# A recommender tower on one core: the loop over four-group bodies written out as one program of sixteen groups

## The chip, the core and the metric

The kernel runs on one core of one Trainium2 chip. The metric is the device time of one execution in microseconds (us). Five engines work side by side, each on its own instruction stream: TensorE (PE, with its weight loads shown as PEld), VectorE (DVE), ScalarE (ACT), GpSimd (POOL), and SyncE (SP), which here only issues DMAs. They meet through semaphores: an instruction may wait until a semaphore has reached a value, and adds to one when it is done.

## The reference

For each of 512 samples, 40 embedding rows of 16 numbers are gathered from 40 tables and stacked to `e`. Three layers then cross the running tensor with `e`, and a small network reads their sums:

```
e = stack([tbl_m[ids[:, m]] for m in range(40)], axis=1)          # 512 x 40 x 16
x = e
for k in (k0, k1, k2):                                            # 128 x 40 x 40, then 128 x 128 x 40 twice
    x = einsum('bhd,bmd,ohm->bod', x, e, k)                       # 512 x 128 x 16
    z.append(sum(x, axis=-1))
h = concatenate(z + [dense_ctx], axis=1)                          # 512 x 400
h = relu(h @ W_top1 + b_top1); h = relu(h @ W_top2 + b_top2); y = h @ W_top3
```

## The kernel before

A token is one pair of sample and embedding column. The 8192 tokens are taken in 16 groups of 512 (`NG = 16`), a group in 4 tiles of 128 tokens (`TPG`). The first layer works on whole groups, the second on tiles; of the third only the sum over the 16 columns is wanted, so each tile leaves small sums in `G`, and one long product ends the kernel, followed by the small network.

**The second layer, a tile.** TensorE makes ten blocks `Y` of 512 columns (L515 to L517, three matmuls each, since the factors are split into a high and a low part). Each block holds four of the 40 fields. `OWNER = "ADAADAADAD"` says who empties it, multiplying each field's 128 columns by that token's own `xtok`: ScalarE the six A blocks, into `scaled` (L318, four instructions a block), VectorE the four D blocks, into a running sum `chain` (L427, four instructions a block). GpSimd adds three of ScalarE's blocks up in `fold` (L257, three additions a tile), and VectorE merges everything into `x2` (L392, four steps a tile, for the tile before). A last pair of matmuls (L491) and a copy (L286) leave the tile's sums in `G`.

**The first layer, for the next group, inside the tiles of this one.** GpSimd computes ten lists of row numbers for the group after next (L216) and gathers its embeddings by ten indirect DMAs (L220): four behind the folds of tile 0, three behind those of tile 1 and three behind those of tile 2. SyncE waits for the gather (`spread`, L185), writes the gathered rows by six DMAs to `scratch` in device memory (L188), waits for them, and reads them back as `A3` (L191) and as seven shifted copies `pairs` (L196), four at once and the others as buffers come free. VectorE multiplies each copy by `A3` (`prod`, L359), seven products a group; three are split into a high part (ScalarE, L280) and a low one (VectorE, L366); TensorE turns the seven into `X1` (L475 to L481), which becomes the operand of the next group's second layer. `position` fixes behind which block each of these steps stands; the first product stands behind block 6 of tile 0. VectorE works in order, so while it waits there for the copies to land it empties no `Y` block.

**The loop.** `over_groups` wraps each engine's stream. With `GPB = 4` the body holds four groups; the hardware loop runs it three times with a register `u`, and then the same body stands once more, written out with `u = 3` (`last`). In the looped bodies a wait value such as `NCH * T + c + 1` depends on `u`, so the engine's sequencer computes it with register instructions; in the last body each such value is a number. Groups 0 to 11 run in the loop, groups 12 to 15 in the written-out body. Gathers for groups 14 and 15 are issued in groups 12 and 13; groups 14 and 15 gather nothing.

```
with eng.Fori(0, BODIES - 1) as u:
    body(u, False)
body(BODIES - 1, True)
```

Of the kernel before, what the change touches and what calls it, by code (L numbers as in the profile page):

```python
# [7 lines left out]
NG = B // GS  # L8
FQ = P // GS
GF = M // FQ  # L10
GPB = 4
BODIES = NG // GPB
TPG = GROUP // P
SB = P // D
HB = SB // 2
# [29 lines left out]
def position(step):  # L45
    if step == "xtok":
        return XTOK_AT
    if step in X1_LAG:
        return position(f"l0_{NC0 - 1}") + X1_LAG[step]
    kind, c = step[:-1], int(step[-1])  # L50
    if kind in ("l0_", "prod"):
        return int(PROD_AT + PROD_APART * c) + (L0_LAG if kind == "l0_" else 0)
    return int(PROD_AT + PROD_APART * c) + SPLIT_LAG[kind]
def prep_steps():
    names = ["xtok"]
    for kind, n in (("prod", NC0), ("ph", NS), ("pl", NS), ("l0_", NC0)):
        names += [f"{kind}{c}" for c in range(n)]
    names += X1_LAG
    return sorted(names, key=position)
def rank(c):  # L60
    return OWNER[:c + 1].count(OWNER[c])
def chunk(u, slot, c):
    k = NC0 * (slot + 1) + c
    return GPB * NC0 * u + k, k % NR, GPB * NC0 // NR * u + k // NR
def split(u, slot, c):
    k = NS * (slot + 1) + c
    number = NC0 * (GPB * u + slot + 1) + c
    free = number - NH + 1 if c >= NH else number - NC0 + NS - NH + 1 if slot >= 0 else None
    return GPB * NS * u + k, k % NH, free
def build(nc, ids, first_row, table, k0a, k0b, k1, k2, ctxT, w1, w1c, b1, w2, b2, w3, ident_in, mask_in,  # L70
# [7 lines left out]
    with ctx:  # L78
# [81 lines left out]
            "out_ready", "stored")]  # L160
        block = ctx.enter_context(nc.Block())
        def over_groups(eng, body):
            with eng.Fori(0, BODIES - 1) as u:
                body(u, False)
            body(BODIES - 1, True)
        def steps_at(slot, last, p):
            return [] if last and slot == GPB - 1 else [n for n in prep_steps() if position(n) == p]
        @block.sync
        def _(sp):
# [10 lines left out]
            def spread(u, slot):  # L180
                g, par = u * GPB + slot + 1, (slot + 1) % 2
                def rows(first, step):
                    return bass.AP(scratch.tensor, (par * ROLLS + first) * GROUP,
                                   [[GROUP, M], [step * GROUP, KC], [1, GROUP]])
                sp.wait_ge(s_gather[par], 16 * GF * (GPB // 2 * u + (slot + 1) // 2 + 1))  # L185
                for r in range(ROLLS // GF):
                    q = r % FQ
                    sp.dma_start(scratch[par, r * GF:(r + 1) * GF, :].rearrange("f (b d) -> b f d", d=D),  # L188
                                 x0g[par][q * GS:(q + 1) * GS, :, :]).then_inc(s_scratch, 16)
                sp.wait_ge(s_scratch, 16 * (ROLLS // GF) * (g + 1))  # L190
                sp.dma_start(A3[par][0:PR, :], rows(0, 0)).then_inc(s_a3, 16)  # L191
                for c in range(NC0):
                    n, buf, _ = chunk(u, slot, c)
                    if slot >= 0 or c >= NR:
                        sp.wait_ge(s_l0, n - NR + 1)
                    sp.dma_start(pairs[buf][0:PR, :], rows(KC * c, 1)).then_inc(s_roll[buf], 16)  # L196
            spread(0, -1)
            sp.dma_start(k2s[:, :, :], k2.rearrange("h (m o) -> h m o", o=O)).then_inc(s_k2, 16)
            def body(u, last):
                for slot in range(GPB - last):  # L200
                    spread(u, slot)
            over_groups(sp, body)
            sp.wait_ge(s_x1free, NG)
            for k in range(3):
# [9 lines left out]
        def _(pool):  # L214
# [22 lines left out]
            def body(u, last):  # L237
                for tile in range(GPB * TPG):
# [20 lines left out]
                    if gathers and j < GATHER_TILES:  # L259
                        gather(slot % 2, range(-(-GF * j // GATHER_TILES), -(-GF * (j + 1) // GATHER_TILES)))  # L260
            over_groups(pool, body)
        @block.scalar
        def _(act):
# [36 lines left out]
            def body(u, last):  # L300
                for slot in range(GPB):
                    for p in range(TPG * NCH):
# [22 lines left out]
                        if c == G_AT:  # L325
                            copy_G(T - 1)
            over_groups(act, body)
            act.wait_ge(s_k2, 16)
            act.wait_ge(s_y, NCH * NTILES)
# [275 lines left out]
```

## Time and profile before

| what | us |
|---|---|
| median of three runs | 732.16 |
| lowest and highest of them | 731.63, 733.88 |
| the profiled execution | 735.69 |
| its span, from its first to its last instruction | 733.9 |

The profile's page gives each engine's busy time in the span, and for each group of instructions its count, mean length, and the idle time just before it with what ended that. The timeline lists single instructions with their start and length in us from the span's start, and in brackets how long the engine had been idle and what released it. The view of one source line gives counts and shortest, median and longest duration in ns, with the first and the last start in us; a "q" after an engine's name marks an instruction of its sequencer (waits, register work, branches, DMA issues), during which the engine itself may be working or idle.

### The profile page before, as it was taken

The numbers are of one execution on the slowest core, as the hardware profiler recorded it, in microseconds if no ns is written. First come the engines' busy times: TensorE is split into PE (matmuls) and PEld (weight loads), VectorE is DVE, ScalarE is ACT, GpSimd is POOL, SyncE is SP. The second block draws the span as 40 slices with busy tenths as digits, with TensorE's granted clock in tenths as the row PEclk, the third lists the DMA queues.
The fourth block names the chain that finished last, engine by engine and source line by source line (L and its number), as shares of the span: only waits on it lengthen the run. The fifth ranks groups of instructions, "written<-read, shape, count | busy, mean of one in ns | idle before, by whom it ended". The sixth has DMA issues, their size and how long they took to land.

```text
span 733.9 us, 13319 instructions
## 1 busy us (share of the span) xinstructions
PE 672.8 (92%) x2752; PEld 472.9 (64%) x2752; DVE 609.3 (83%) x1542; ACT 520.1 (71%) x1753; POOL 526.9 (72%) x443
## 2 busy tenths in 40 slices
PE   0379999999989999999999999999999999998998
PEld 0246767677666766676667767676767676773583
DVE  1649898888989898989798998989898989888290
ACT  1338777777777777778777777687778787886293
POOL 6538888998979798988789888888797874552000
PEclk9999999999999999999999999999999999997799
DMA  6361120302031212122120303031312121100000
GB/s 203 98 232 50 37 83 13 108 10 97 20 89 29 79 40 76 44 59 60 26 95 10 96 19 100 17 90 29 84 36 78 43 77 41 47 1 29 0 1 0
DMA packets 56679, 43.08 MB, mean 59 GB/s; under 512 B 37007, under 2 KB 40335, under 8 KB 56352
## 3 DMA queue, kind: packets, MB, share of 16 engines
q1 hardware_dynamic: 51488, 41.08, 18.5%
q0 software_dynamic: 5120, 1.32, 1.9%
q14 instruction: 59, 0.48, 0.2%
q8 instruction: 12, 0.20, 0.1%
HBM read 40.41 MB, written 1.97 MB: 58 GB/s over the span
## 4 chain that ended last, share of the span: by engine, by line
issue 33%; POOL 29%; PE 27%; DVE 6%; DMA 3%; SPq 1%; POOLq 1%; ACT 1%; DVEq 0%; ACTq 0%
POOL x0g L220 17%; POOL fold L257 9%; PE Y L515 5%; PE Y L517 5%; PE Y L516 5%; DVE chain L427 2%; POOL diag L247 2%; PE X L481 2%; DMA pairs<-scratch 2%; DVE pairs L359 1%; PE X L542 1%; PE X L540 1%; PE X L541 1%; DVE chain L392 1%; PE GB L491 1%
## 5 line engine op out<-in xcount | busy, mean ns | idle before, releaser
L318 ACT ACTIVATE scaled<-Y,xtok 128x128 f32<-128x128 f32 x1536 | 421.1, 380 | 107.1 <-PE Y L517 106.3
L515 PE MATMUL Y<-k1lo,x1hi 128*128 128x512 f32 x640 | 290.4, 454 | 20.1 <-DVE chain L427 18.6
L517 PE MATMUL Y<-k1hi,x1lo 128*128 128x512 f32 x640 | 253.1, 396 | 0.0
L516 PE MATMUL Y<-k1hi,x1hi 128*128 128x512 f32 x640 | 252.5, 395 | 0.0
L220 POOL DMA_INDIRECT x0g<-in_table,rows_now x160 | 221.0, 1381 | 42.2 <-issue 37.8
L427 DVE SCALAR_TENSOR_TENSOR chain<-Y,xtok,chain 128x128 f32<-128x128 f32 x768 | 213.0, 339 | 23.7 <-PE Y L517 23.7
L257 POOL TENSOR_TENSOR fold<-fold,scaled 128x512 f32<-128x512 f32 x128 | 183.8, 1436 | 12.5 <-ACT scaled L318 0.6
L515 PEld LDWEIGHTS Y<-k1lo,x1hi 128*128 128x128 f32 x640 | 120.5, 188 | 80.4 <-DVE chain L427 37.0
L516 PEld LDWEIGHTS Y<-k1hi,x1hi 128*128 128x128 f32 x640 | 121.0, 189 | 35.6 <-issue 14.4
L517 PEld LDWEIGHTS Y<-k1hi,x1lo 128*128 128x128 f32 x640 | 120.6, 188 | 30.3
L359 DVE TENSOR_TENSOR pairs<-pairs,A 120x512 f32<-120x512 f32 x112 | 108.9, 973 | 30.9 <-DMA pairs<-scratch 30.9
L257 POOL TENSOR_TENSOR fold<-scaled 128x512 f32<-128x512 f32 x64 | 84.4, 1318 | 68.7 <-ACT scaled L318 68.7
L427 DVE SCALAR_TENSOR_TENSOR chain<-Y,xtok,scaled 128x128 f32<-128x128 f32 x256 | 71.8, 342 | 5.1 <-PE Y L517 4.0
L481 PE MATMUL X<-pairs,w 120*128 120x512 f32 x128 | 65.6, 594 | 1.7 <-DVE pairs L359 1.7
L280 ACT ACTIVATE pairs_hi<-pairs 120x512 fp32r<-120x512 f32 x48 | 30.3, 632 | 47.5 <-DVE pairs L359 47.5
L392 DVE TENSOR_TENSOR chain<-chain,scaled 128x512 f32<-128x512 f32 x65 | 44.9, 691 | 7.9 <-ACT scaled L318 4.8
L475 PE MATMUL X<-pairs_lo,w0hi 120*128 120x512 f32 x48 | 22.6, 470 | 30.2 <-DVE pairs_lo L366 30.2
L392 DVE TENSOR_TENSOR chain<-chain,fold 128x512 f32<-128x512 f32 x65 | 44.3, 681 | 0.0
L366 DVE TENSOR_TENSOR pairs_lo<-pairs,pairs_hi 120x512 fp32r<-120x512 f32 x48 | 40.5, 843 | 3.0 <-ACT pairs_hi L280 3.0
L491 PE MATMUL GB<-diag,x 64*128 64x164 f32 x260 | 36.1, 354 | 6.2 <-DVE x L392 6.2
L491 PEld LDWEIGHTS GB<-diag,x 64*128 64x128 f32 x260 | 19.8, 186 | 30.3 <-issue 22.3
L247 POOL TENSOR_TENSOR diag<-xtok,mask 128x160 f32<-128x160 f32 x64 | 35.5, 555 | 2.8 <-POOL rows_now L216 1.9
(77 smaller groups left out, 460.3 us busy)
## 6 DMA issues: line engine op xcount, KB each, us to landing
pairs<-scratch SPq DMA_DIRECT2D x112, 240.0 KB
A<-scratch SPq DMA_DIRECT2D x16, 240.0 KB
k1raw<-in_k SPq DMA_DIRECT2D x1, 2560.0 KB, 10.8
x0g<-in_table,rows_now POOLq DMA_INDIRECT x160, 2.8
k2s<-in_k SPq DMA_DIRECT2D x1, 2560.0 KB, 9.2
scratch<-x0g SPq DMA_DIRECT2D x96, 20.0 KB, 1.7
pairs<-in_w SPq DMA_DIRECT2D x3, 256.0 KB, 3.0
w2s<-in_w SPq DMA_DIRECT2D x1, 512.0 KB, 3.9
```

The source lines that it names most:

```text
L220: nc.gpsimd.indirect_dma_start(x0g[buf][:, f, :], None, table, bass.IndirectOffsetOnAxis(ap=rows_now[buf][:, f:f + 1], axis=0)).then_inc(s ...
L247: nc.gpsimd.tensor_tensor(diag[tile % 2][:, 0:M, :], xtok[slot % 2][:, j, :].unsqueeze(2).to_broadcast([P, M, HB]), mask[:, :].unsqueeze(1 ...
L257: nc.gpsimd.tensor_tensor(sums[:, :], scaled[:, 1, :] if a == 2 else sums[:, :], scaled[:, a, :], ALU.add).then_inc(s_fold, 1)
L318: ins = nc.scalar.activation(scaled[:, rank(c) - 1, i * O:(i + 1) * O], Y[(NCH * tile + c) % YB][:, i * O:(i + 1) * O], ACT.Copy, scale=xt ...
L359: nc.vector.tensor_tensor(pairs[buf][0:PR, :], pairs[buf][0:PR, :], A3[par][0:PR, :], ALU.mult).then_inc(s_prod, 1)
L392: nc.vector.tensor_tensor(to, a, b, ALU.add).then_inc(s_merge, 1)
L427: nc.vector.scalar_tensor_tensor(out=chain[tile % 2][:, i * O:(i + 1) * O], in0=Y[(NCH * tile + c) % YB][:, i * O:(i + 1) * O], scalar=xto ...
L481: nc.tensor.matmul(X1[:, :], w0[:, (c - NS) * O:(c - NS + 1) * O], pairs[buf][0:PR, :], start=False, stop=(c == NC0 - 1)).then_inc(s_l0, 1)
L491: ins = nc.tensor.matmul(GB2[:, h, 0:MH * HB], x2[buf][rows, :], diag[buf][rows, :, :].rearrange("p m b -> p (m b)"), start=True, stop=True)
L515: nc.tensor.matmul(y, hi[:, tok], k1lo[:, cols], start=True, stop=False)
L516: nc.tensor.matmul(y, hi[:, tok], k1hi[:, cols], start=False, stop=False)
L517: nc.tensor.matmul(y, lo[:, tok], k1hi[:, cols], start=False, stop=True).then_inc(s_y, 1)
```

## The change

One body of sixteen groups takes the place of the loop over bodies of four. Since `u` is now the number 0 throughout, no register is left in any wait value or address; each engine's stream holds its sixteen groups one behind the other. The order of the work on each engine, its tiles, its semaphores and the values waited for are the same.

```diff
-GPB = 4
-BODIES = NG // GPB
+GPB = NG
+BODIES = 1
...
         def over_groups(eng, body):
-            with eng.Fori(0, BODIES - 1) as u:
-                body(u, False)
             body(BODIES - 1, True)
```

## Rows read from the trace of the kernel before

**Rows 1.** The profile's page: its first line, and a queue of section 3.

```profile
span 733.9 us, 13319 instructions
...
q14 instruction: 59, 0.48, 0.2%
```

**Rows 2.** Timeline of ACT: first `scaled` of groups 1 to 4, 7, 8, 11 to 14.

```profile
85.37 0.62 ACT L318 ACTIVATE scaled<-Y,xtok 128x128 f32<-128x128 f32 x2 [0.60 <-PE Y L517]
...
124.59 0.62 ACT L318 ACTIVATE scaled<-Y,xtok 128x128 f32<-128x128 f32 x2 [0.60 <-PE Y L517]
...
163.79 0.62 ACT L318 ACTIVATE scaled<-Y,xtok 128x128 f32<-128x128 f32 x2 [0.60 <-PE Y L517]
...
204.39 0.62 ACT L318 ACTIVATE scaled<-Y,xtok 128x128 f32<-128x128 f32 x2 [2.00 <-PE Y L517]
...
322.20 0.62 ACT L318 ACTIVATE scaled<-Y,xtok 128x128 f32<-128x128 f32 x2 [0.60 <-PE Y L517]
...
362.77 0.62 ACT L318 ACTIVATE scaled<-Y,xtok 128x128 f32<-128x128 f32 x2 [1.98 <-PE Y L517]
...
480.43 0.62 ACT L318 ACTIVATE scaled<-Y,xtok 128x128 f32<-128x128 f32 x2 [0.60 <-PE Y L517]
...
518.48 0.62 ACT L318 ACTIVATE scaled<-Y,xtok 128x128 f32<-128x128 f32 x2 [0.69 <-DVE chain L427]
...
557.96 0.63 ACT L318 ACTIVATE scaled<-Y,xtok 128x128 f32<-128x128 f32 x2 [0.62 <-PE Y L517]
...
596.08 0.62 ACT L318 ACTIVATE scaled<-Y,xtok 128x128 f32<-128x128 f32 x2 [0.63 <-PE Y L517]
```

**Rows 3.** View of line 163, the loop's own instructions on ACT.

```profile
L163 ACTq FUSED_REGOPS  x3: 59/59/59, 42.3 to 362.5; - x3
...
L163 ACTq COMPARE_BRANCH  x3: 40/45/45, 201.6 to 517.0; - x3
```

**Rows 4.** Timeline of DVE: first product for the next group, in groups 7, 11, 12, 13, 14.

```profile
328.82 1.59 DVE L359 TENSOR_TENSOR pairs<-pairs,A 120x512 f32<-120x512 f32 x1 [1.80 <-DMA pairs<-scratch]
...
486.64 0.69 DVE L359 TENSOR_TENSOR pairs<-pairs,A 120x512 f32<-120x512 f32 x1 [1.39 <-DMA pairs<-scratch]
...
525.36 1.53 DVE L359 TENSOR_TENSOR pairs<-pairs,A 120x512 f32<-120x512 f32 x1 [1.99 <-DMA pairs<-scratch]
...
563.90 1.02 DVE L359 TENSOR_TENSOR pairs<-pairs,A 120x512 f32<-120x512 f32 x1 [1.06 <-DMA pairs<-scratch]
...
601.30 1.75 DVE L359 TENSOR_TENSOR pairs<-pairs,A 120x512 f32<-120x512 f32 x1 [0.34 <-DMA pairs<-scratch]
```

**Rows 5.** Timeline of POOL: third fold of tile 0 in groups 7 and 13.

```profile
328.57 1.29 POOL L257 TENSOR_TENSOR fold<-fold,scaled 128x512 f32<-128x512 f32 x1
...
564.52 1.57 POOL L257 TENSOR_TENSOR fold<-fold,scaled 128x512 f32<-128x512 f32 x1
```

**Rows 6.** Timeline of POOL: eighth and ninth gather issued in groups 6 and 12.

```profile
313.71 1.43 POOL L220 DMA_INDIRECT x0g<-in_table,rows_now  x1 [0.15 <-issue]
315.44 1.46 POOL L220 DMA_INDIRECT x0g<-in_table,rows_now  x1 [0.30 <-issue]
...
549.39 1.33 POOL L220 DMA_INDIRECT x0g<-in_table,rows_now  x1 [0.15 <-issue]
551.02 0.94 POOL L220 DMA_INDIRECT x0g<-in_table,rows_now  x1 [0.30 <-issue]
```

**Rows 7.** Timeline of DVE: the merge beside the ninth gather, groups 6 and 12.

```profile
315.40 0.68 DVE L392 TENSOR_TENSOR chain<-chain,fold 128x512 f32<-128x512 f32 x1
...
551.18 0.68 DVE L392 TENSOR_TENSOR chain<-chain,fold 128x512 f32<-128x512 f32 x1
```

**Rows 8.** Timeline of SP: the issue of `A3`'s read, groups 7 and 13.

```profile
323.64 0.78 SPq L191 DMA_DIRECT2D A<-scratch  x1
...
558.90 0.77 SPq L191 DMA_DIRECT2D A<-scratch  x1
```

**Rows 9.** View of line 426, waits inside VectorE's sums (durations in ns).

```profile
L426 DVEq ALU_OP  x576: 40/40/40, 48.9 to 518.0; - x192
```

## The prediction

> **What bounds the kernel now.** The first line of the page gives the span to be divided up, 733.9 us [rows 1]; the profiled execution took 735.69 us, 3.53 more than the median of 732.16. I then read the timeline of ScalarE at the first instruction of each group [rows 2]; the differences are the lengths of the groups. Groups 1 and 2 take 39.22 and 39.20 us, group 3 takes 40.60 (163.79 to 204.39), groups 4 to 6 together 117.81 (39.27 each), group 7 40.57, groups 8 to 10 together 117.66 (39.22 each), group 11 38.05, group 12 39.48, group 13 38.12. Two things are to be seen. Groups 3 and 7, which end at the two taken branches of the loop, are 1.4 us longer than their neighbours. And apart from that there are two lengths, one near 38.1 and one near 39.2 to 39.5, with nothing between.
>
> The reason for the two lengths stands in VectorE's first product of each group [rows 4]. It is a step that always waits for a DMA, and what follows on VectorE, which empties four of ten Y blocks, is queued behind it. In group 7 its data are there at 328.82, 6.62 us after the group's start, and it ends at 330.41, 8.21 after. In group 12 it starts 6.88 after and ends 8.41 after. In groups 11, 13 and 14 it starts 6.21, 5.94 and 5.22 after and ends 6.90, 6.96 and 6.97 after. So it ends at one of two moments, about 1.3 us apart, and which one decides the length: groups 11 and 13 are the short ones, 7 and 12 long ones. What lies between the two moments is one fold on GpSimd. In group 7 GpSimd's third fold began at 328.57, 6.37 after the start and 0.25 before the product's data came; it is 1.29 long, and the product, alone 0.69, took 1.59. In group 13 the third fold began at 564.52, 6.56 after the start, when the product had already begun; there the fold was the one stretched, to 1.57 [rows 4, 5]. Whichever of the two comes first, the other waits. That makes a deadline: data before about 6.4 us in the loop, 6.5 in the written-out body, and the group costs 38.1; after it, 39.2 or more.
>
> By the lengths, of groups 1 to 10 none meets the deadline. Group 11 is the first that does, by little, and 12 misses it. Group 12's embeddings and those of group 13 were still gathered by looped code; the first data gathered by written-out code are those of group 14, which arrive in group 13, and those of group 15, which arrive in group 14. They come 5.94 and 5.22 after the start.
>
> **The change part by part.**
>
> *The branches.* Two of the three are taken. ScalarE's branch instruction itself takes 40 to 45 ns and its next instruction after a taken one, the register work of the new pass, ends the edge [rows 3]; ScalarE then stood idle for 2.00 and 1.98 us before its first block, against 0.60 in other groups and 0.69 behind the third branch, which falls through [rows 2]. All of that goes. It is worth 40.60 - 39.20 = 1.40 and 40.57 - 39.22 = 1.35 us, and about 0.2 in group 4, the rest of the disturbance: 3.0 us. The Trainium skill (Advanced Engine Details and Errata, Control Flow Timing) puts a compare-and-branch at about 108 ns; three of them on one engine would be an estimate of 0.3 us, so by that figure alone this part would be below what can be measured. The idle time of two taken edges says ten times that.
>
> *The register instructions.* They disappear with the loop: inside VectorE's sums alone 576 of 40 ns [rows 9], 23 us over twelve groups; in the written-out body waits on numbers stand in their place. I cost them at nothing by themselves: the sequencer runs ahead while the engine works on the instruction before, and group 12, written out but late with its product, was no shorter than a looped one (39.48 against 39.2). Without the cover they would be 23/12 = 1.9 us a group on VectorE. The 0.3 by which group 12 was longer is the bound on the other side: constant waits that need an instruction of their own cost up to that.
>
> *What the constants do to the transfers.* SyncE's issues and GpSimd's gathers come closer together. In group 6 (looped) the eighth gather starts 8.49 before the next group and the ninth ends 5.30 before it, 1.43 and 1.46 long; in group 12 they start 8.57 before and end 6.00 before, 1.33 and 0.94 long [rows 2, 6]. The ninth is short where it starts before VectorE's merge (551.02 against 551.18) and long where the merge came first (315.44 against 315.40) [rows 6, 7]. So the gather is done 0.70 earlier, and `A3` is asked for 0.94 after the start in group 13 instead of 1.44 in group 7 [rows 8], the products' data come 5.94 after instead of 6.62. This is the part that counts: it carries the data across the deadline. Taken from the looped groups (6.62, 6.21 and 6.88 in groups 7, 11 and 12, less 0.70) data would come 5.5 to 6.2 after the start; the two that are to be seen in written-out code came at 5.94 and 5.22. The deadline is 6.5.
>
> The Trainium skill (SBUF — State Buffer, Who interferes with whom) has the rule that a VectorE instruction with two SBUF inputs and a GpSimd instruction that reads SBUF exclude each other, the first to issue keeping the port to its end; the product and the third fold do just that. But the same section infers that such a VectorE instruction does not hold up the writing of a gather's descriptors. By that, the merge is not what shortens the ninth gather, the 0.70 us would be owed to something else in the last groups and need not come in all of them; that is the second rival below.
>
> *The sum.* Groups 1 to 13 take 596.08 - 85.37 = 510.71 us now [rows 2]. At the length of group 13, the one group whose own data and whose predecessor's instructions are written out, they take 13 x 38.12 = 495.56: 15.15 less, of which 3.0 are the branches. Group 0 is late for a cause the change leaves (its data come behind the start's large loads), groups 14 and 15 and the tail are written out already; I leave them. The profiled execution would go from 735.69 to 720.5. I allow one group that misses the deadline, since early groups have the latest data: 39.48 - 38.12 = 1.36 back. That is 13.8 us, from the median: 732.16 - 13.8 = 718.4.
>
> **The rivals.**
>
> *Half of the groups miss.* If something moves the data by half a microsecond in some groups, as fetches of code by DMA beside the writes to scratch might, six of thirteen pay 1.36: 8.2 us back, a gain of 7, 725 us. For it: 6.5 less 5.94 is a margin of only 0.6. Against: looped groups away from the branches are the same to 0.1 us.
>
> *All miss.* The ninth gather passes the merge by 0.16 us; if in steady state the merge comes first again, data come at 6.6 to 6.9 in every group and each is like group 12: 13 x 39.48 = 513.24, 2.5 more than now, 734.7 us, slower by 0.35%. It decides at 6.5 us after the group's start. Against it stand both written-out groups that gather.
>
> *Code that is run only once has to be fetched.* The queue of such transfers moved 0.48 MB in the kernel before [rows 1]; more may come. If ScalarE or VectorE stood still for it once a group for 0.5 us, 13 groups would give 6.5 back, 725; at the 1.4 of a taken edge 18 back, 736. Against it: groups 1 and 2 are run by code met for the first time, and take 39.2 like groups 8 to 10; group 13, new code too, is the shortest but one.
>
> *Only the branches.* Each group keeps its present length, and 3.0 us go: 729.2.
>
> **How the numbers follow.** This kernel's measurement can tell about 0.3%, 2.2 us. All or nearly all groups meet the deadline: 0.73 (714.5 to 722.5: none to four misses at 1.36 above 717.0, and 2.5 below that for group 0 and group 14). About half miss, or a light fetch cost: 0.13 (723 to 728). Only the branches, or ten misses: 0.05 (728 to 734, 0.02 of it below 730). All miss: 0.05, and heavy fetching: 0.02, both slower. Faster than 714.5: 0.02. So faster 0.90, same 0.03, slower 0.07. The range 714.5 to 727 leaves out less than 2 in 10.
>
> **What would show it.** Right: ScalarE's groups start 38.1 us apart from group 1 to 13, none 40.6; the first product ends 6.9 to 7.0 us after each start; the ninth gather is 0.94 long; ScalarE's idle time before a group is 0.6 throughout. Wrong: groups of 39.5 with products that start past 6.5; gaps of over 1 us on ScalarE or VectorE with nothing to wait for, at places that drift from group to group; or a third length that neither code shows now.

## The result

The changed kernel takes 723.75 us (723.45 to 724.51, four runs); the kernel before, with one more run than in the table above, 733.02. The ratio is 0.987 (0.984 to 0.990): faster by 1.3%, some 9.3 us. The profiled execution took 724.51 us, 11.2 less than that of the kernel before. In the experiments below one execution, the slowest of six of the version with two early gathers and TensorE looped (720.27 us, 1.5% above the fastest), counts as slow; without it that version's median is 713.90.

The page of the changed kernel, its first line and the chain of work that ended last, followed back from the last instruction, by engine:

```profile
span 722.7 us, 11034 instructions
...
PE 65%; DVE 21%; issue 5%; DMA 4%; SPq 2%; POOL 2%; ACT 1%; DVEq 0%; ACTq 0%
```

2285 instructions fewer are executed [rows 1]: some 3100 of the loop (register work, branches) go, and some 840 waits more stand as instructions of their own. Most of the chain now lies on TensorE and VectorE; in the kernel before it was issue 33%, GpSimd 29% and TensorE 27%.

The timeline of ScalarE at the first instruction of groups 1 to 6, 8, 9 and 14 (L316 is what L318 was; the line numbers differ from kernel to kernel):

```profile
84.66 0.63 ACT L316 ACTIVATE scaled<-Y,xtok 128x128 f32<-128x128 f32 x2 [0.62 <-PE Y L515]
...
122.80 0.63 ACT L316 ACTIVATE scaled<-Y,xtok 128x128 f32<-128x128 f32 x2 [0.62 <-PE Y L515]
...
162.28 0.62 ACT L316 ACTIVATE scaled<-Y,xtok 128x128 f32<-128x128 f32 x2 [0.62 <-PE Y L515]
...
199.44 0.62 ACT L316 ACTIVATE scaled<-Y,xtok 128x128 f32<-128x128 f32 x2 [0.63 <-PE Y L515]
...
238.92 0.63 ACT L316 ACTIVATE scaled<-Y,xtok 128x128 f32<-128x128 f32 x2 [0.62 <-PE Y L515]
...
278.40 0.62 ACT L316 ACTIVATE scaled<-Y,xtok 128x128 f32<-128x128 f32 x2 [0.62 <-PE Y L515]
...
354.63 0.63 ACT L316 ACTIVATE scaled<-Y,xtok 128x128 f32<-128x128 f32 x2 [0.62 <-PE Y L515]
...
394.09 0.63 ACT L316 ACTIVATE scaled<-Y,xtok 128x128 f32<-128x128 f32 x2 [0.35 <-PE Y L515]
...
584.66 0.62 ACT L316 ACTIVATE scaled<-Y,xtok 128x128 f32<-128x128 f32 x2 [0.63 <-PE Y L515]
```

Read against [rows 2]: no group is 40.6 long and no idle time of 2 us is left. Eight of thirteen groups are 38.1 long (1 at 38.14, 6 and 7 at 38.11 each, 9 to 12 together 152.45, 13 at 38.11). Groups 2, 4, 5 and 8 are 39.5, and group 3, with 37.16, has a length that the kernel before never showed. Groups 1 to 13 take 500.00 us instead of 510.71; the start up to group 1 is 0.7 shorter, the rest from group 14 on 0.3 longer. That is the whole difference of the spans, 11.2.

VectorE's first product in groups 2, 3, 4 and 13, on its timeline:

```profile
129.92 1.28 DVE L357 TENSOR_TENSOR pairs<-pairs,A 120x512 f32<-120x512 f32 x1 [2.24 <-DMA pairs<-scratch]
...
167.42 0.69 DVE L357 TENSOR_TENSOR pairs<-pairs,A 120x512 f32<-120x512 f32 x1 [0.25 <-DMA pairs<-scratch]
...
206.10 1.75 DVE L357 TENSOR_TENSOR pairs<-pairs,A 120x512 f32<-120x512 f32 x1 [1.77 <-DMA pairs<-scratch]
...
552.17 1.34 DVE L357 TENSOR_TENSOR pairs<-pairs,A 120x512 f32<-120x512 f32 x1 [0.74 <-DMA pairs<-scratch]
```

It starts 7.12, 5.14, 6.66 and 5.63 us after its group and ends 8.40, 5.83, 8.41 and 6.97 after, so there are three moments of ending now: ahead of the second fold, ahead of the third, and behind both. Group 3's data came just before the second fold, which began 5.15 after the start.

GpSimd's eighth and ninth gather in group 3 and in group 12:

```profile
191.47 1.33 POOL L218 DMA_INDIRECT x0g<-in_table,rows_now  x1
193.10 1.29 POOL L218 DMA_INDIRECT x0g<-in_table,rows_now  x1 [0.30 <-issue]
...
537.95 1.33 POOL L218 DMA_INDIRECT x0g<-in_table,rows_now  x1
539.58 0.94 POOL L218 DMA_INDIRECT x0g<-in_table,rows_now  x1 [0.30 <-issue]
```

In all groups but 3 the ninth gather is the short one, as in group 12 of before [rows 6]. In group 3, cut by 0.95 us, GpSimd had not caught up; its last gathers lie some 0.6 us later against the next group, and group 4 misses the deadline.

The other three misses come from the writes. SyncE's timeline before groups 2 and 3, the six writes and the read of `A3` that waits for them:

```profile
119.39 4.21 SPq L186 DMA_DIRECT2D scratch<-x0g  x6
124.85 0.77 SPq L189 DMA_DIRECT2D A<-scratch  x1
...
158.81 2.82 SPq L186 DMA_DIRECT2D scratch<-x0g  x6
162.88 0.78 SPq L189 DMA_DIRECT2D A<-scratch  x1
```

5.46 us from the first write to the read, against 4.07. The view of the DMA queues in the first of these stretches (119.4 to 124.9) has a line that the second lacks:

```profile
q8 instruction: 1, 0.02, 1.4%
```

One packet of 16 KB, 1.22 us long. It is code for TensorE: queue 8 moves 22 or 23 packets in every version with TensorE written out, 12 or 13 in every other. Before groups 5 and 8 there is one too, and the writes take 4.84 and 5.77 us; in ten of the other groups from 1 to 14 they take 4.06 to 4.16, and in one, where a packet began 0.4 us ahead of them, 4.53.

### The profile page after: what moved, and what is told of

It is laid out like the page before. It is cut to its first block, busy times and chain, and to the rows that moved or that the text cites. A ratio compares the mean times of both kernels' runs of the same rounds, so it can differ in the third digit from the quotient of the medians.

```text
span 722.7 us, 11034 instructions
## 1 busy us (share of the span) xinstructions
PE 672.4 (93%) x2752; PEld 472.7 (65%) x2752; DVE 608.1 (84%) x1542; ACT 520.5 (72%) x1753; POOL 502.1 (69%) x443
## 3 DMA queue, kind: packets, MB, share of 16 engines
q1 hardware_dynamic: 51488, 41.08, 18.8%
## 4 chain that ended last, share of the span: by engine, by line
PE 65%; DVE 21%; issue 5%; DMA 4%; SPq 2%; POOL 2%; ACT 1%; DVEq 0%; ACTq 0%
PE Y L513 16%; PE Y L515 15%; PE Y L514 14%; DVE chain L425 9%; PE X L479 7%; DVE pairs L357 5%; DVE pairs_lo L364 4%; DVE chain L390 4%; PE GB L489 3%; DMA pairs<-scratch 2%; POOL x0g L218 2%; SPq L186 1%; PE X L539 1%; PE X L538 1%; PE X L540 1%
## 5 line engine op out<-in xcount | busy, mean ns | idle before, releaser
L316 ACT ACTIVATE scaled<-Y,xtok 128x128 f32<-128x128 f32 x1536 | 421.5, 378 | 106.1 <-PE Y L515 104.5
L218 POOL DMA_INDIRECT x0g<-in_table,rows_now x160 | 201.4, 1259 | 42.2 <-issue 38.3
L473 PEld LDWEIGHTS X<-pairs_lo,w0hi 120*128 120x128 f32 x48 | 9.3, 194 | 40.1 <-issue 30.6
```

The lines of the kernel that those rows point to most:

```text
L218: nc.gpsimd.indirect_dma_start(x0g[buf][:, f, :], None, table, bass.IndirectOffsetOnAxis(ap=rows_now[buf][:, f:f + 1], axis=0)).then_inc(s ...
L316: ins = nc.scalar.activation(scaled[:, rank(c) - 1, i * O:(i + 1) * O], Y[(NCH * tile + c) % YB][:, i * O:(i + 1) * O], ACT.Copy, scale=xt ...
```

## The experiments

**Who carries the gain.** In the first five kernels some engines are written out and the others keep the loop over four-group bodies:

```diff
         def over_groups(eng, body):
+            if eng in (nc.vector,):     # the engines written out
+                for u in range(BODIES):
+                    body(u, u == BODIES - 1)
+                return
             with eng.Fori(0, BODIES - 1) as u:
```

*All but TensorE.* 

> TensorE keeps its loop over four-group bodies, the four other engines are written out. In the changed kernel the first product for the next group came behind GpSimd's third fold in groups 2, 4, 5 and 8; in 2, 5 and 8 a 16 KB packet of TensorE's code (1.15 to 1.22 us long, at 120.95, 237.02 and 354.75 us) lay inside the six writes to scratch, whose last landing came 0.8 to 1.7 us later than in its neighbours. Theory 'TensorE's code traffic makes the misses': the loop before showed such packets only in the first pass and in the written-out last body, so here at most one or two groups miss, and the time falls below the changed kernel by some three times 1.36 us: about 719.5 us (717.5 to 721.5), 0.6% below the changed kernel's 723.75. Rival 'the late landings have another cause (the reads, GpSimd's order), or TensorE's constants carry part of the gain': 723.5 us or more, with as many long groups as in the changed kernel.

Measured: 721.25 us, ratio 0.982 (0.980 to 0.985). ScalarE's timeline, groups 1, 2 and 14:

```profile
83.14 0.63 ACT L322 ACTIVATE scaled<-Y,xtok 128x128 f32<-128x128 f32 x2 [0.62 <-PE Y L521]
...
122.61 0.62 ACT L322 ACTIVATE scaled<-Y,xtok 128x128 f32<-128x128 f32 x2 [0.62 <-PE Y L521]
...
580.10 0.62 ACT L322 ACTIVATE scaled<-Y,xtok 128x128 f32<-128x128 f32 x2 [0.62 <-PE Y L521]
```

Group 1 is 39.47 long, groups 2 to 13 together 457.49, 38.12 each: one miss instead of four. It comes in the first pass, where TensorE still fetches its loop's body, and a packet lies inside its writes. The time is at the upper end of what the first theory gave; its interval just touches the changed kernel's.

*ScalarE and VectorE.* 

> Only ScalarE and VectorE are written out; TensorE, GpSimd and SyncE keep their loops. Theory 'VectorE's register work is what made the gathers late': in the looped groups the eighth gather ended 0.85 us after VectorE's first merge of the tile, as in the written-out ones, and that merge started 0.15 us later behind a register instruction of its own wait. So with VectorE written out the ninth gather is 0.94 long, groups are 38.1 us, the two long groups at the branches are gone too, and the time is 717.5 to 722 us. Rival 'the constants of GpSimd and SyncE brought the data forward': groups stay at 39.2, only the branches' 3.0 us go, and the time is about 730 us.

Measured: 723.19 us, 0.987 (0.983 to 0.990), 1.2 above the first theory's range and far from the rival. In the profile all groups from 1 to 13 but one are 38.0 to 38.2 long; the second misses, with no packet inside its writes.

*GpSimd and SyncE.* 

> Only GpSimd and SyncE are written out; TensorE, ScalarE and VectorE keep their loops. Theory 'VectorE's register work is what made the gathers late': the ninth gather stays at 1.4 to 1.5 us, and the data, brought forward only by SyncE's closer issues (0.08 us each), still come after the third fold has begun in most groups; groups 39.2, both long groups at the branches stay, 730 to 734 us. Rival 'their constants brought the data forward': groups of 38.1 except at the branches, about 722 us.

Measured: 733.25 us, 1.000 (0.997 to 1.003). Its profiled run was the fastest of ten, 730.21, with the looped groups 2, 5, 6 and 11 short, whose data came 5.97 to 6.41 us after the start, just ahead of the third fold. That fold begins at 6.57 here and not at 6.37 as in the looped groups of before, so the deadline itself moved by 0.2; the data come near it, not clear of it. Eighth and ninth gather in a looped group, GpSimd's timeline:

```profile
387.48 1.42 POOL L224 DMA_INDIRECT x0g<-in_table,rows_now  x1 [0.15 <-issue]
389.20 1.48 POOL L224 DMA_INDIRECT x0g<-in_table,rows_now  x1 [0.30 <-issue]
```

GpSimd's own constants don't shorten its gathers.

*TensorE.* 

> Only TensorE is written out; the four other engines keep their loops. Theory 'TensorE's part of the change is only its code traffic, which costs where it carries data across the deadline': in the looped groups the data are behind the deadline already, so the packets cost at most the rest up to VectorE's next slot; the groups stay 39.2, the branches' 3.0 us stay, 732 to 735 us against 733. Rival 'TensorE's register work held the groups up': a gain of 2 us or more, below 731 us. Second rival 'each packet inside the writes costs its 1.3 us anyhow': three or four of them, 736.5 us or more.

Measured: 733.24 us, 0.998 (0.996 to 1.001). TensorE's register work held nothing up that could be measured. In its profile group 5 has a packet inside its writes, which take 5.08 us, and group 6 has none; they are 39.22 and 39.21 long, so here the packet cost nothing, the data being late anyway.

*VectorE alone.* 

> Only VectorE is written out; the four other engines keep their loops. Theory 'VectorE's register work ahead of its merges is what made the gathers late': the ninth gather is 0.94 long in the looped groups, and these are 38.1 long except near the two taken branches, where ScalarE still stands idle for 2 us: 10 to 11 of thirteen groups short, 722.5 to 728 us against 733. Rival 'ScalarE's constants are needed too': groups of 39.2, 731 to 735 us.

Measured: 722.77 us, 0.987 (0.983 to 0.992): one engine written out gives as much as all five, though not by the same parts: the branches' idle time stays, and TensorE's later packets do not come. ScalarE's timeline at groups 6, 7 and 8, and below it GpSimd's at the eighth and ninth gather of group 8:

```profile
275.83 0.63 ACT L322 ACTIVATE scaled<-Y,xtok 128x128 f32<-128x128 f32 x2 [0.60 <-PE Y L521]
...
313.79 0.62 ACT L322 ACTIVATE scaled<-Y,xtok 128x128 f32<-128x128 f32 x2 [0.60 <-PE Y L521]
...
353.05 0.62 ACT L322 ACTIVATE scaled<-Y,xtok 128x128 f32<-128x128 f32 x2 [1.89 <-PE Y L521]
```

```profile
382.20 1.33 POOL L224 DMA_INDIRECT x0g<-in_table,rows_now  x1
383.83 0.94 POOL L224 DMA_INDIRECT x0g<-in_table,rows_now  x1 [0.30 <-issue]
```

The branch costs ScalarE its 1.9 us as before, and group 7 is 39.26 long; group 6 is 37.96, since the gathers are the short ones, though GpSimd's code is the loop's. No group from 1 to 13 misses.

**Where the misses come from.** In the next two the changed kernel's TensorE waits some times more at its start:

```diff
             pe.wait_ge(s_const, 32)
             pe.wait_ge(s_w0lo, 1)
+            for _ in range(48):         # 112 in the second
+                pe.wait_ge(s_const, 32)
+                pe.wait_ge(s_w0lo, 1)
```

*48 more.* 

> The changed kernel with 48 more waits on TensorE at its start, on semaphores that stand long since, in the time in which TensorE waits for the first products anyway. They do nothing but move each place in TensorE's stream where a new packet of code is fetched 48 instructions, some 5 us, ahead. Theory 'a packet of TensorE's code inside the writes to scratch makes the miss': taken from the changed kernel's times, none of the moved packets falls into the 4.2 us of writes before groups 2 to 14, so groups 2, 5 and 8 are 38.1 long (none or one of the thirteen misses), and the time falls by 3 to 5.4 us: 718.3 to 721 us. Rival 'those groups miss for another cause': groups 2, 5 and 8 stay at 39.5, 723 to 724.5 us.

Measured: 726.74 us, 0.989 (0.985 to 0.993). ScalarE's timeline, groups 1, 2, 4 and 5:

```profile
86.16 0.63 ACT L316 ACTIVATE scaled<-Y,xtok 128x128 f32<-128x128 f32 x2 [0.62 <-PE Y L518]
...
125.62 0.62 ACT L316 ACTIVATE scaled<-Y,xtok 128x128 f32<-128x128 f32 x2 [0.62 <-PE Y L518]
...
201.85 0.62 ACT L316 ACTIVATE scaled<-Y,xtok 128x128 f32<-128x128 f32 x2 [0.62 <-PE Y L518]
...
241.32 0.63 ACT L316 ACTIVATE scaled<-Y,xtok 128x128 f32<-128x128 f32 x2 [0.62 <-PE Y L518]
```

Groups 1, 4, 8, 11 and 14 miss, where none was to, and the time lies above both ranges. My forecast of where the packets would lie was wrong: up to group 14 they came 0 to 9.7 us earlier than in the changed kernel, not some 5 us each. The rule itself held: before these five groups, and before no other from 1 to 14, a packet of TensorE's code begins inside the writes. Groups 2 and 5, long in the changed kernel, are short here. Queue 8 in the stretch of writes before group 1 (82.4 to 87.9):

```profile
q8 instruction: 1, 0.02, 1.6%
```

*112 more.* 

> The same with 112 more waits. Theory 'a packet of TensorE's code inside the writes to scratch makes the miss': the moved packets fall 1.1, 1.8 and 2.2 us behind the start of the writes that are read in groups 4, 7 and 10, so these are the long ones (39.5), and 2, 5 and 8 are short; the time is about the changed kernel's, 720 to 725 us. Rival 'another cause': the long groups are 2, 5 and 8 again.

Measured: 724.17 us in one run. Groups 7 and 10 are long, 4 is not, and again packets begin inside the writes before those two and no others from 1 to 14. ScalarE at groups 6 to 8:

```profile
275.99 0.63 ACT L316 ACTIVATE scaled<-Y,xtok 128x128 f32<-128x128 f32 x2 [0.62 <-PE Y L518]
...
314.11 0.63 ACT L316 ACTIVATE scaled<-Y,xtok 128x128 f32<-128x128 f32 x2 [0.62 <-PE Y L518]
...
353.59 0.63 ACT L316 ACTIVATE scaled<-Y,xtok 128x128 f32<-128x128 f32 x2 [0.62 <-PE Y L518]
```

Over the changed kernel, these two and the first experiment, 11 of 56 groups (1 to 14 in each) have such a packet begin inside their writes, and all 11 miss. Of the 45 without, one does, group 4 of the changed kernel behind its short group 3. A packet is not enough by itself: with ScalarE and VectorE, or VectorE alone, written out, group 1 has one and meets the deadline, because its gathers were done 0.4 to 0.9 us earlier.

**The deadline by itself.** In the last three, two of the ten gathers go ahead of the folds of tile 0, where GpSimd is idle:

```diff
+                    if gathers and j == 0:
+                        gather(slot % 2, range(2))
                     sums = fold[tile % 2]
...
                     if gathers and j < GATHER_TILES:
-                        gather(slot % 2, range(-(-GF * j // GATHER_TILES), -(-GF * (j + 1) // GATHER_TILES)))
+                        gather(slot % 2, (range(2, 5), range(5, 8), range(8, 10))[j])
```

*In the kernel before, loop and all.* 

> The kernel before, loop and all, with two of the ten gathers of a group moved from behind the folds to ahead of them: in tile 0 GpSimd stands idle some 2 to 3 us before its first fold. Gathers behind the folds of tiles 0, 1, 2: three, three, two. Theory 'what the constants gave is only data that meet the deadline of the third fold': with one gather less in tile 2 the data come some 1.8 us earlier, about 4.8 to 5.4 us after a group's start, so the looped groups fall to 38.1 or, where the data come before the second fold (5.0), to 37.2 as group 3 of the changed kernel did; the two long groups at the branches stay. 733 less 11 to 22: 711 to 723 us, without a single constant. Rival 'the groups are long because of the register work itself': no more than 2 us, 731 or more. Second rival 'the early gathers push the folds back and ScalarE waits for them': 733 or more.

Measured: 723.16 us, 0.986 (0.981 to 0.991). ScalarE at groups 6 to 9, and VectorE's first product of group 6:

```profile
281.03 0.63 ACT L320 ACTIVATE scaled<-Y,xtok 128x128 f32<-128x128 f32 x2 [0.59 <-PE Y L519]
...
318.19 0.63 ACT L320 ACTIVATE scaled<-Y,xtok 128x128 f32<-128x128 f32 x2 [0.59 <-PE Y L519]
...
356.76 0.63 ACT L320 ACTIVATE scaled<-Y,xtok 128x128 f32<-128x128 f32 x2 [2.01 <-PE Y L519]
...
397.53 0.63 ACT L320 ACTIVATE scaled<-Y,xtok 128x128 f32<-128x128 f32 x2 [0.59 <-PE Y L519]
```

```profile
285.77 0.96 DVE L361 TENSOR_TENSOR pairs<-pairs,A 120x512 f32<-120x512 f32 x1
```

The product no longer waits at all, it starts 4.74 after the group, and looped groups away from the branches take 37.16 us (group 11: 37.24), with every register instruction in place. At the second branch 38.57 and 40.77: the edge costs 1.41 and 3.61, 5.0 us, where group 8's first product ends 8.7 us after its start and not 5.7; the first costs 5.7. Group 1, the first behind the start, takes 40.83. With these the median comes out 0.16 above the range.

*With all engines but TensorE written out.* 

> All engines but TensorE written out, with the same two gathers ahead of the folds. Theory 'deadline': the data come 4 to 5 us after a group's start, before the second fold, no packet of code can carry them past the third, and the groups are 37.2 to 38.1 long: 709 to 720.5 us, below all the versions so far. Rival 'TensorE and VectorE alone set 38.1, and group 3 of the changed kernel only borrowed its 0.95 us from group 4': 719.5 to 721 us. Second rival 'the folds come later': 722 or more.

Measured: 714.99 us (709.34 to 720.27), 0.975 (0.971 to 0.978), below both kernels. The chain that ended last in its profile, and ScalarE at groups 1, 2 and 14:

```profile
PE 87%; DVE 5%; DMA 3%; issue 2%; SPq 2%; POOL 1%; ACT 0%; DVEq 0%
```

```profile
85.02 0.63 ACT L324 ACTIVATE scaled<-Y,xtok 128x128 f32<-128x128 f32 x2 [0.62 <-PE Y L523]
...
122.18 0.63 ACT L324 ACTIVATE scaled<-Y,xtok 128x128 f32<-128x128 f32 x2 [0.62 <-PE Y L523]
...
570.49 0.63 ACT L324 ACTIVATE scaled<-Y,xtok 128x128 f32<-128x128 f32 x2 [0.62 <-PE Y L523]
```

Twelve of thirteen groups take 37.16, one behind the other: the 0.95 us need not be paid back in the next group. Group 10 takes 39.55, because its data come late, 5.78 us after its start. In group 9 GpSimd stands idle for 0.86 us between two gathers of tile 0, 0.30 in other groups, while an 8 KB packet passes on queue 14, the other engines' queue of code:

```profile
392.95 2.57 POOL L224 DMA_INDIRECT x0g<-in_table,rows_now  x1 [0.86 <-issue]
```

The writes begin 3.91 us before group 10, 4.86 before group 9. The next version shows the same gap in its group 9. The profiled execution is the fastest of six; what the slower ones did has no trace.

*With all engines written out.* 

> The changed kernel, all engines written out, with two gathers ahead of the folds of tile 0. Theory 'packets of TensorE's code cost only where they carry data across a deadline': with the data near 4.8 us a packet inside the writes (0.7 to 1.7 us more) brings them to 5.5 to 6.5, past the second fold but before the third; groups with a packet are 38.1 long, the others 37.2, two to four of thirteen with one: 2 to 4 us above the version with TensorE looped at most, 711 to 719 us. Rival 'a program written out on all engines loses more than that': 720 or more.

Measured: 717.39 us (715.10 to 719.21), 0.979 (0.975 to 0.982); against the version before it, the intervals overlap. Ten of thirteen groups take 37.16, and group 10 has its 39.55 as in that version. Of two with a packet inside their writes one takes 37.16 and one 41.07. Group 12, with 41.08, has a packet 2.3 us ahead of its writes, and these begin 0.8 us later than in group 12 of the version before, though the last gather starts at the same place.

What a miss costs there is more than the 0.9 that I expected, and the traces show where it goes. VectorE's last step of a merge in group 10 of the version with TensorE looped, second tile:

```profile
435.32 1.24 DVE L398 TENSOR_TENSOR x<-chain 128x128 f32<-128x128 f32 x1
```

It takes 0.29 to 0.43 us in the groups of 37.16; here it lies beside a fold, since with three gathers and not four behind the folds of tile 0 the folds of the next tile begin sooner (13.2 us after the start, 15.0 in a 38.1 group of the changed kernel). TensorE's matmuls for `G` wait 1.22 us for it. All seven groups of over 39 us in these three versions (1, 4 and 8; 10; 5, 10 and 12) have such a step of 1.24 to 1.37 and TensorE waiting for it, no other of their groups 1 to 13 has, and none of the changed kernel's.

## Why the prediction was right, and where it was off

*The two lengths and the deadline* held. The first products of groups 1 to 13 in the changed kernel end 5.8, 7.0 or 8.4 us after the start, and looped code with early data runs at 37.16, so it is the data's lateness, not the register work as such, that made looped groups long. That a third, still shorter length lay ahead of the second fold I had not seen; no looped group of before came near it, and in group 14 the data came 0.07 us behind that fold (5.22 and 5.15 after the start). It is one of the signs that I had named for being wrong, and so are the four groups of 39.5 whose products start past 6.5. The Trainium skill's rule (SBUF — State Buffer, Who interferes with whom), first to issue keeps the port, agrees with these three moments.

*The branches* held: 2.0 us of idle time and both long groups are gone. VectorE alone written out keeps ScalarE's idle 1.9 and the longer groups beside it.

*What the constants do to the transfers* held in kind and was put down too broadly. I spoke of SyncE's and GpSimd's constants as well; written out alone they give nothing that can be measured, and VectorE's alone bring all thirteen groups ahead of the deadline. The path goes through VectorE's first merge of the tile. In group 6 of the kernel before it started 8.61 us ahead of the next group and in group 12 8.79 ahead, and a register instruction for its own wait (L383) stands ahead of the late one:

```profile
313.59 0.69 DVE L392 TENSOR_TENSOR chain<-chain,scaled 128x512 f32<-128x512 f32 x1
...
549.17 0.69 DVE L392 TENSOR_TENSOR chain<-chain,scaled 128x512 f32<-128x512 f32 x1
```

```profile
L383 DVEq ALU_OP  x48: 45/45/57, 43.1 to 509.7; - x48
```

The eighth gather ended 0.86 us after that merge did both times [rows 6], and 0.85 to 0.86 after it before each of groups 1 to 14 in both kernels. The ninth then starts 0.15 us or more ahead of the second merge and is short, or 0.01 to 0.04 behind it, before all twelve groups that looped code gathers for (once, before group 4 of the changed kernel, 0.21 behind), and ends 0.81 to 0.82 after it. So some 0.2 us on VectorE became 0.7 on GpSimd and 1.1 to 1.3 a group. That it is this one of VectorE's register instructions is read from the trace; no run changed it alone. That the gather waits for a merge goes against the inference in the Trainium skill (SBUF — State Buffer, Who interferes with whom) that such a VectorE instruction leaves descriptors alone; here a change of VectorE's code alone took the ninth gather before groups 2 to 12 from 1.45 to 1.49 us down to 0.94, and the measurement decides. A gather also reads its row numbers from `rows_now`, and no run tells whether that reading or the writing of descriptors waits.

*The sum* is the term that was mis-sized. One miss at 1.36 was allowed, four came: 5.4 us, less 0.95 for the short group 3. That makes 10.7 us in groups 1 to 13 where 13.8 were forecast, and between the medians 9.3. The time, 723.75, lies above the stretch of the main case (714.5 to 722.5), in the one given 0.13; the range held it because that rival, "half of the groups miss" by fetched code beside the writes, had been let in. Four of thirteen groups missed, three by such a packet and the fourth behind the short group 3. What I had not worked out is that TensorE's looped body was fetched in the first pass alone: before, its packets, 6 up to 190 us, stopped until the last body; written out, one comes about every 30 us to the end, and the writes fill 4.1 of each 38 us. The Trainium skill (Runtime: NRT & Kernel Launch, Instruction fetch mechanics) calls the crossing of a code block mostly hidden. For TensorE it was: in groups 1 to 13 of the changed kernel it has no idle time of over 0.37 us that nothing else explains. For the writes it was not: in the eleven groups they took 0.7 to 1.7 us longer.

*The rivals* "all miss", heavy fetching and "only the branches" fell: eight groups are short, neither ScalarE nor VectorE has the gaps, and 723.75 is well below 729. Queue 14, where that rival had more code to come, moved less, 42 packets instead of 59 [rows 1]; it was TensorE's that rose, from 12 to 22.

Open: why group 0 became 0.6 us longer, and why single executions of the version with early gathers and TensorE looped differ by up to 11 us.

## What to carry to other kernels

When a loop's passes have two lengths and nothing between, look for an instruction that ends at one of two moments, and for the instruction of another engine that stands between them; then ask what would bring its data in ahead of that one, since moving two gathers into idle time gave as much here (0.986) as removing every register instruction (0.987). Find out which engine's constants matter by writing out one at a time: here one did, and TensorE's code, fetched to the end once its loop was gone, cost part of the gain. A program written out has DMA traffic of its own, and the place to look for it is a short chain of transfers that an engine waits for.

## What the runs showed of the hardware that was not expected

In the changed kernel one 16 KB packet of code among six writes of 20 KB made them last 4.8 to 5.8 us instead of 4.07, while it took 1.2 itself. A gather on GpSimd, 0.94 us long when it starts ahead of VectorE's 0.68 us merge, takes 1.46 when it starts 0.04 behind it. In the kernel before, six 8 KB packets of code follow one another on queue 14 at each of the two taken branches (200.7 to 206.4 and 359.1 to 364.6 us); whether ScalarE's 2.0 us of idle time there is a wait for one of them is not shown.
